# Four output tiles accumulated together, later adjacency lots, and filler matmuls in a graph transformer layer

### Which function is being tuned?

```python
xn = _layernorm(x)
x = x + gnn(xn) + mix(xn)        # both read the same xn
x = x + ffn(_layernorm(x))

# gnn: a sparse matrix times a dense one
support = xn @ weight
out = segment_sum(support[src] * edge_vals[:, None], dst, 1250) + bias
# mix: attention over 8 heads with 32 slices each
q = softmax(x_mid @ Wq, -1); k = softmax(x_mid @ Wk, -2); v = x_mid @ Wv
out = (q @ (k^T v)) @ W_out + b_out
# ffn: pools all nodes, picks 2 of 8 experts, applies both to all nodes
aw = softmax(x @ attn_w + attn_b, axis=1); pooled = sum(x * aw, axis=1)
gates = softmax(pooled @ gate_w + gate_b)          # the best two, normed
h = gelu(x @ w1[e] + b1[e]); eo = gelu(h @ w2[e] + b2[e])
out = sum_e g[e] * eo
```

### Which lines change?

Fourteen lots stand beside the tiles 3 to 9 of the projections, and eleven behind them. The output tiles 0 to 3 are accumulated together in four banks, one row group after the other (`first_outs(k)`), with the remaining lots, the softmax and the small products between the row groups; ScalarE and VectorE round each row group for the four tiles at once (`round_rows`, `rest_rows`). The tiles 4 to 9 follow one at a time as before. The value products (`product_vo`) stand around the last turn of `q`. The check whether edges are missing from the lots is made before the eleven late lots; the late lots and their rows take one of two matrices in DRAM by its result. The transposes of the normalised tiles (`turn_x2`) come in other places. Between the last output tile and the experts stand 33 matmuls whose result is not used (`keep_busy`).

```diff
-    SLOTS = [0, 0, 0] * 3 + [1, 1, 1] * (T - 3) + [1, 1, 1, 1, 0, 0]
+    SLOTS = [0, 0, 0] * 3 + [0, 1, 1] + [1, 0, 1] * (T - 4) + [1] * 11
+    LOTS_BEFORE = sum(SLOTS[:3 * T])
+    G = 4
...
+            pe.wait_ge(S("w_out_in"), 16)
+            product_vo(0)
+            turn_q(T - 2)
+            product_vo(1)
             wait_free(pe, "k_max_t")
...
+            product_vo(2)
+            product_vo(3)
             wait_free(pe, "k_max_b")
...
+            def first_outs(k):
+                pe.wait_ge(S("rows_lo"), k + 1)
+                wait_drained(pe, ("support", k))
+                hi, lo = rows_hi[ROW_SLOT[k]], rows_lo[ROW_SLOT[k]]
+                for m in range(G):
+                    if k == 0:
+                        wait_free(pe, ("out", m))
+                    cols = slice(P * m, P * m + P)
+                    mm(pt(("out", m))[:], hi[:, cols], sup_hi[:, k, :], start=(k == 0), stop=False)
+                    mm(pt(("out", m))[:], hi[:, cols], sup_lo[:, k, :], start=False, stop=False)
+                    last = mm(pt(("out", m))[:], lo[:, cols], sup_hi[:, k, :], start=False, stop=False)
+                last.then_inc(S("rows_done"), 1)
+
+            first_outs(0)
+            LOTS_IN = {(0, 3): 0, (0, 7): 1, (1, 1): 2, (1, 4): 3, (1, 7): 4, (1, 9): 5}
...
+            first_outs(1)
+            adj_signal(slot_groups(3 * T + 6))
             turn_kxn(0)
...
+            first_outs(2)
+            adj_signal(slot_groups(3 * T + 7))
...
+            adj_signal(slot_groups(3 * T + 8))
+            first_outs(3)
...
+            adj_signal(slot_groups(3 * T + 9))
+            first_outs(4)
+            adj_signal(slot_groups(3 * T + 10))
+            for k in range(5, T):
+                first_outs(k)
...
+            TURNS = {G: [0], G + 1: [1, 2], G + 2: [3, 4], G + 3: [5], G + 4: [6]}
+            for m in range(T):
+                if m >= G:
+                    wait_free(pe, ("out", m))
+                    pe.wait_ge(S("a_lo"), m - G + 1)
+                    out_rows(m)
+                if m == T - 1:
+                    turn_x2(T - 3)
+                    turn_x2(T - 2)
+                pe.wait_ge(S("q_lo"), m + 1)
...
+            def keep_busy(n):
+
+                for i in range(n):
+                    mm(pt("pooled")[:], sup_hi[:, 0, 0:P], sup_hi[:, 0, :], start=True, stop=True)
+
+            wait_free(pe, "pooled")
+            keep_busy(8)
+            turn_x2(T - 1)
+            keep_busy(2)
...
             end(nc.tensor.transpose(pt("score_max")[0:1, 0:P], neg[:, 2 * T:2 * T + 1], ident[:]), "score_max")
+            keep_busy(1)
...
             end(mm(pt("score_b")[:, 0:1], ones[0:1, :], tiny[0:1, 1:2], start=True, stop=True), "score_b")
+            keep_busy(4)
...
             end(last, "gates")
+            keep_busy(18)
...
+            def round_rows(k):
+                if k == 0:
+                    act.wait_ge(S("rows_whole"), 1)
...
+                if k >= 7:
+                    act.wait_ge(S("rows_done"), {7: 4, 8: 6, 9: 7}[k])
+                act.wait_ge(S(f"adj_in{k}"), 16)
+                cp(rows_hi[ROW_SLOT[k]][:], AT[:, k, 0:G * P]).then_inc(S("rows_hi"), 1)
...
+            def rest_rows(k):
+                v.wait_ge(S("rows_hi"), k + 1)
+                tt(rows_lo[ROW_SLOT[k]][:], AT[:, k, 0:G * P], rows_hi[ROW_SLOT[k]][:].bitcast(F32), ALU.subtract
+                   ).then_inc(S("rows_lo"), 1)
...
+            RESTS = {0: [G + 1], 2: [G + 2], G: [G + 3], G + 1: [G + 4], G + 2: [G + 5]}
+            RESTS_Q = {0: [G], 1: [G + 1], 2: [G + 2], G: [G + 3], G + 1: [G + 4], G + 2: [G + 5]}
+            TURNED = {2: [0], G: [1, 2], G + 1: [3, 4], G + 2: [5], G + 3: [6], G + 4: [7, 8]}
```

More of the change, by code:

```diff
@@ L42, in build @@
     NG = NB // Q
-    IW = 160
+    IW = 250
     EP = 125
@@ L260, in rows_read @@
             last = lambda k: min(P * (k + 1), N) - 1
-            at = lambda k: max(last(k) // (RB * Q) + 2, sum(SLOTS[:3 * T]) if k >= FREE else 0)
-            return [k for k in range(T) if at(k) == g]
-        EARLY = [k for g in range(NG) for k in rows_read(g)]
+            return [k for k in range(T) if last(k) // (RB * Q) + 2 == g]
+        READ_EARLY = [k for g in range(LOTS_BEFORE) for k in rows_read(g)]
+        READ_LATE = [k for k in range(T) if not any(k in rows_read(g) for g in range(NG))]
         def slot_groups(k):
@@ L375, in _, with send_lots @@
             sp.dma_start(gb_row[:], gate_b.rearrange("(o e) -> o e", o=1)).then_inc(S("gate_in"), 16)
[L377 to L395, removed]
+            def send_lots(lots, source):
+                for g in lots:
+                    wait_drained(sp, ("adj", g))
+                    for a, b in STAGE_PARTS:
+                        sp.dma_start(adj_blocks[g * Q:g * Q + Q, a:b].rearrange("b q l -> q b l"),
+                                     stage[a:b, g % 3]).then_inc(S(f"adj_out{g % 3}"), 16)
+                    for k in rows_read(g):
+                        if k == FREE:
+                            sp.wait_ge(S("rows_done"), 2)
+                        if k > FREE:
+                            sp.wait_ge(S("at_pad"), 2)
+                        for i in range(3):
+                            if g - 2 - i >= 0:
+                                sp.wait_ge(S(f"adj_out{i}"), 32 * ((g - 2 - i) // 3 + 1))
+                        sp.dma_start(AT[:, k, 0:N], source(k, P)).then_inc(S(f"adj_in{k}"), 16)
+            send_lots(range(LOTS_BEFORE), lambda k, rows: adj[P * k:P * k + rows, :])
             sp.wait_ge(S("missing_known"), 1)
@@ L398, in _ @@
             with sp.If(missing != 0):
+                for i in range(3):
+                    sp.wait_ge(S(f"adj_out{i}"), 32 * ((LOTS_BEFORE + 2 - i) // 3))
                 sp.dma_start(rep_src, as_list(src)).then_inc(S("list_in"), 16)
@@ L412, in _ @@
             sp.sem_inc(S("rows_whole"), 1)
+            wait_filled(sp, ("support", T - 1))
+            sp.dma_start(w_in_sb[:], w_in.rearrange("(c p) n -> p c n", p=P)).then_inc(S("w_in_in"), 16)
+            whole = sp.value_load(missing_i[0:1, 1:2], min_val=0, max_val=1)
+            of_whole = lambda k, rows: both[bass.ds(whole, 1)][:, P * k:P * k + rows, :].rearrange("o r n -> (o r) n")
+            send_lots(range(LOTS_BEFORE, NG), of_whole)
+            for k in READ_LATE:
+                rows = min(P, N - P * k)
+                lots = (P * k + rows - 1) // (RB * Q) + 1
+                for i in range(3):
+                    sp.wait_ge(S(f"adj_out{i}"), 32 * ((lots + 2 - i) // 3))
+                sp.dma_start(AT[0:rows, k, 0:N], of_whole(k, rows)).then_inc(S(f"adj_in{k}"), 16)
             sp.dma_start(aw_b[:], attn_w.rearrange("d o -> (d o)").partition_broadcast(P)).then_inc(S("gate_in"), 16)
@@ L590, in project @@
                 end(last, use)
[L592 to L618, removed]
@@ new lines, in _ @@
+            for t in range(T):
+                if t == 2:
+                    turn_edges()
+                adj_signal(slot_groups(3 * t))
+                wait_drained(pe, ("x_t", t))
+                wait_free(pe, ("support", t))
+                if t == 0:
+                    pe.wait_ge(S("w_gnn_lo"), C)
+                if t + 1 < T:
+                    turn_x(t + 1)
+                project(("support", t), t, w_gnn_hi, w_gnn_lo, True)
+                if t == 5:
+                    wait_free(pe, "covered")
+                    pe.wait_ge(S("covered"), 1)
+                    end(mm(pt("covered")[0:1, 0:1], covered[0:GR, :], ones[0:GR, 0:1], start=True, stop=True),
+                        "covered")
+                adj_signal(slot_groups(3 * t + 1))
+                wait_free(pe, ("qk", t))
+                if t == 0:
+                    for m in range(C):
+                        wait_drained(pe, ("w_qk", m))
+                    wait_drained(pe, "b_qk")
+                    pe.wait_ge(S("pick_b"), 3)
+                mm(pt(("qk", t))[:], pick_b[:], b_parts[:], start=True, stop=False)
+                project(("qk", t), t, w_qk_hi, w_qk_lo, False)
+                adj_signal(slot_groups(3 * t + 2))
@@ L627, in _ @@
             end(last, "k_max_t")
[L628 to L632, removed]
+            pe.wait_ge(S("missing_known"), 1)
+            wait_drained(pe, ("adj", LOTS_BEFORE - 1))
+            wait_drained(pe, ("adj", LOTS_BEFORE - 2))
+            missing = pe.value_load(missing_i[0:1, 0:1], min_val=-NE, max_val=NE)
+            with pe.If(missing != 0):
+                with pe.Fori(0, FB * EC) as n:
+                    pe.wait_ge(S("rep_hot"), n + 1)
+                    mm(bank[0][:, 0:FSPAN], rep_row[0:EP, :], rep_col[0:EP, :], start=True, stop=True).then_inc(S("rep_done"), 1)
+            with pe.Else():
+                pe.nop()
+            product_vo(2)
+            product_vo(3)
             wait_free(pe, "k_max_b")
@@ L717, in _, with out_rows @@
                 end(last, ("z", h))
+            adj_signal(slot_groups(3 * T + 9))
```

(137 more changed lines are left out.)

276 lines of the change are left out of this document (105 added, 171 removed).

### What does the profiler show before the change?

The page is one execution under the profiler, slowest core; times in us unless marked ns, Lnnn a source line. Parts: engine busy times, 40 slices in busy tenths (PEclk is TensorE's granted clock), DMA queues, the critical chain, the costliest instruction groups (busy, mean ns, idle before and its releaser), DMA issues.

```text
span 332.0 us, 5437 instructions
## 1 busy us (share of the span) xinstructions
PE 289.9 (87%) x2091; PEld 227.9 (69%) x2091; DVE 231.5 (70%) x479; ACT 142.6 (43%) x253; POOL 14.2 (4%) x33
## 2 busy tenths in 40 slices
PE   0999959969999948998989999999995399999994
PEld 0887748857787825455848888888883278878882
DVE  4788999979999957913346777777776325535775
ACT  0533412434324334313232567777763148744432
POOL 5071000000000001000000000000000000000000
PEclk9999998999999978999999999999997569999998
DMA  7940002576999992849700000000000270000222
GB/s 240 377 137 23 0 0 50 80 150 118 151 114 155 123 152 35 209 88 288 289 0 2 0 0 3 0 0 3 0 0 0 74 244 0 2 0 32 96 98 87
DMA packets 43945, 28.37 MB, mean 85 GB/s; under 512 B 34644, under 2 KB 36079, under 8 KB 43919
## 3 DMA queue, kind: packets, MB, share of 16 engines
q1 hardware_dynamic: 42095, 26.45, 36.4%
q10 hardware_dynamic: 1344, 1.18, 1.2%
q0 software_dynamic: 480, 0.39, 0.5%
HBM read 19.20 MB, written 8.81 MB: 84 GB/s over the span
## 4 chain that ended last, share of the span: by engine, by line
PE 65%; DVE 16%; DMA 10%; ACT 3%; issue 2%; SPq 2%; DVEq 0%; ACTq 0%
PE bank L777 9%; DMA adjacency<-stage 8%; PE bank L800 8%; PE bank L690 7%; PE bank L692 7%; PE bank L691 7%; PE bank L644 5%; PE bank L588 4%; PE bank L571 3%; PE bank L535 2%; SPq L380 1%; PE bank L631 1%; DVE stats L1034 1%; DVE hot_space L1150 1%; PE bank L740 1%
## 5 line engine op out<-in xcount | busy, mean ns | idle before, releaser
L690 PE MATMUL bank<-sup_hi,a_hi 128*128 128x512 f32 x100 | 39.9, 399 | 0.5 <-DVE a_lo L1293 0.5
L692 PE MATMUL bank<-sup_hi,a_lo 128*128 128x512 f32 x100 | 39.1, 391 | 0.0
L691 PE MATMUL bank<-sup_lo,a_hi 128*128 128x512 f32 x100 | 38.9, 389 | 0.0
L811 ACT COPY stage<-bank 125x500 f32<-125x500 f32 x25 | 14.4, 577 | 44.5 <-PE bank L571 35.1
L571 PEld LDWEIGHTS bank<-hot_space 128*128 128x128 bf16 x750 | 21.5, 97 | 13.8 <-issue 13.6
L571 PE MATMUL bank<-hot_space 128*128 128x50 bf16 x750 | 23.5, 185 | 7.1 <-DVE hot_space L1150 7.0
L1150 DVE TENSOR_TENSOR hot_space<-hot_space,wgt_b 128x1500 bf16<-128x1500 bf16 x25 | 23.3, 933 | 0.0
L690 PEld LDWEIGHTS bank<-sup_hi,a_hi 128*128 128x128 f32 x100 | 18.8, 188 | 4.4 <-issue 0.9
L921 ACT CAST a_hi<-adj_space 128x1280 fp32r<-128x1280 f32 x9 | 11.4, 1267 | 24.4 <-PE bank L740 23.5
L692 PEld LDWEIGHTS bank<-sup_hi,a_lo 128*128 128x128 f32 x100 | 18.8, 188 | 4.0
L691 PEld LDWEIGHTS bank<-sup_lo,a_hi 128*128 128x128 f32 x100 | 18.8, 188 | 3.6
(11 more groups left out here) (255 smaller groups left out, 646.2 us busy)
## 6 DMA issues: line engine op xcount, KB each, us to landing
adj_space<-adjacency SPq DMA_DIRECT2D x9, 625.0 KB, 7.3
adjacency<-stage SPq DMA_DIRECT2D x25, 218.8 KB
x_sb<-in_x SPq DMA_DIRECT2D x10, 256.0 KB, 8.1
out_y<-x_a SPq DMA_DIRECT2D x7, 256.0 KB
w_in_t<-in_w_in_turned ACTq DMA_DIRECT2D x1, 1024.0 KB, 8.3
adj_space<-in_L_gnn_weight SPq DMA_DIRECT2D x4, 256.0 KB, 7.5
adj_space<-in_L_mix_W_out SPq DMA_DIRECT2D x1, 1024.0 KB, 7.5
w_in_sb<-in_L_mix_W_in SPq DMA_DIRECT2D x1, 1024.0 KB, 7.8
```

The lines of the kernel that those rows point to most:

```text
L690: mm(pt(("out", m))[:], hi, sup_hi[:, k, :], start=(k == 0), stop=False)
L691: mm(pt(("out", m))[:], hi, sup_lo[:, k, :], start=False, stop=False)
L692: mm(pt(("out", m))[:], lo, sup_hi[:, k, :], start=False, stop=False)
L811: cp(out_ap, in_ap).then_inc(drained[turn[use][0]], 1)
```

### What were the times without the change?

| | before |
|---|---|
| median of three runs | 338.15 us |
| the profiled execution's own time | 333.73 us |
| its span in the profile | 332.0 us |
| mean granted TensorE clock | 0.954 |
| TensorE matmul busy | 289.9 us, 87% |
| VectorE busy | 231.5 us, 70% |
| ScalarE busy | 142.6 us, 43% |
| largest share of the chain that ended last | TensorE 65%, VectorE 16%, DMA 10% |

### Did it help?

Change in run time: -5.9%.

The changed kernel took 316.47 us (median of 4 runs, 316.09 to 318.29), beside 337.08 us for the kernel before (334.21 to 338.2): a ratio of 0.9406, 95% interval 0.9366 to 0.9447. The changed kernel took nearly the same both times; the kernel before did not, and what made it some 6 us slower in the first comparison no run here shows.

A forecast was written before the change was run, and what follows sets the result against it. From the projections to the first output tile, TensorE and VectorE together were taken to set the pace. Terms 7 + 5 + 4 - 6 - 2 + 4 = 12 us, or a little more with overlap, gave 324 us, range 312 to 334 us.

The forecast's parts named there:

- overlap: Over the whole kernel: the terms sum to 12 us, or a little more where the stages overlap.
- Seven lots out of the projections: In the projections: taking seven lots away saves about 1 us per lot, 7 us.
- the stretch of 6.00 us: In the projections: a stretch said to hold three lots, with VectorE busy 5.97 of 6.00 us and TensorE 5.26.
- after which TensorE alone sets the pace: In the projections: with seven lots fewer, a 7 us saving, VectorE no longer paces the stage beside TensorE.
- The fuller stretch behind the projections: Behind the projections: value products and first rows fill the softmax wait and keep the clock, saving 5 us.
- covered waits: Behind the projections: matmuls of three further output tiles cover waits for rows and eviction, perhaps 4 us.
- the returning lots: Behind the projections: the seven lots come back later and cost some 6 us of TensorE time.
- the products fill the wait for the softmax of q: Behind the projections: value products, with the first rows, fill TensorE's 3.97 us softmax wait; part of a 5 us saving.
- VectorE was to cost 2 us: After the four tiles: VectorE, close to full, normalises ten tiles behind only six tiles of matmuls, giving back 2 us.
- The fillers were to hold the clock: Before the experts: filler matmuls hold the clock, which stood at 0.50 there, and return about 4 us.
- The 18 last ones fit into the wait for weights: Before the experts: the last 18 fillers fit into the weight wait; given as reason for the 4 us return.

### Why was the prediction right, and which terms missed?

The prediction said 324 us, from 312 to 334 us, as a sum of terms with 12 us between them. That sum gives 326.15 us from 338.15 us; the other 2 us it put down to overlap. The kernel went from 337.08 to 316.47 us, and from 330.63 to 317.58 us in a second comparison. The mechanism was right in the main; the terms missed by 0.75 to 1.5 us each, in both directions, and that these misses cancel is luck.

**The main cause is the new order of TensorE's work behind the projections: four output tiles accumulated together give it work while rows, lots (50 rows of the adjacency each) and softmax are still under way.** With the lots at late places the piece from the last projection to the last output tile took 148.76 us with output tiles one after the other (idle 13.1 us, granted clock 0.94), and 131.34 us in the changed kernel (idle 2.8 us, clock 1.00). In time: late lots without the joint tiles, with the weight load put early, took 338.91 us, 2.4% more than the kernel before; the joint tiles with the lots at their old places took 321.16 us, 3.5% less than it; both together 317.58 us, 4.1% less. Moving the value products and adding the fillers, without joint tiles, changed nothing (330.44 against 330.63 us), though that placement left the wait for the softmax of q at 4.5 us. "Joint tiles" here includes the rounding by row groups and the places of the value products, of the last turn of q and of other small operations; these were not taken apart. With the lots at their old places 2.9 us of the 5.2 us of idle time saved stood at the softmax of q, ahead of the first row group, and 2.3 us behind it, so not all of the gain is due to the joint accumulation itself.

- Seven lots out of the projections were to save 7 us. With the lots put back the projections took 89.95 us, without them 82.20 us: 7.75 us. The sum was right, its make-up was not: up to the start of the fourth tile of the projections 3.5 us were saved (25.44 us against 21.89 us), where TensorE had waited 2.16 us for the operands of the first lot, and 4.2 us over the other tiles. The reading behind it was loose too: the stretch of 6.00 us that was said to hold three lots holds two lots of TensorE's. The step "after which TensorE alone sets the pace" failed: TensorE still waited 0.4 to 0.7 us for the one-hot operands of seven of the fourteen lots, 4.2 us in all, and in the projections 52 of the 82 us of the chain that ended last are VectorE's, 19 us TensorE's.
- The fuller stretch behind the projections was to give 5 us, covered waits 4 us, and the returning lots to take 6 us. The joint tiles gave 7.5 us with the lots at their old places, against 9 us forecast, and the lots took 4.8 us back: 2.7 us net against 3 us forecast. That the products fill the wait for the softmax of q held only together with the rest: moved in the kernel before, TensorE still waited 4.51 us for it, and most of them ran at half clock.
- VectorE was to cost 2 us, with ten tiles to normalise behind six tiles of matmuls. Beside the output tiles it cost nothing: TensorE was busy without a gap from 182.0 to 235.5 us, though VectorE was busy 9.38 of 10 us in a stretch of it. At the end it did: VectorE began to add the last tile to x 0.63 us after the tile's last matmul, and 0.04 us after it in the kernel before. The changed kernel without its fillers took 81.68 us from the last output tile to the end, 0.97 us more than the kernel before (80.71 us). So the term was 0.6 us by this delay, and at most about 1 us by the piece.
- The fillers were to hold the clock and return 4 us. Beside the changed kernel without them (81.68 us for the last piece) they returned 2.9 us in the first trace (78.83 us) and 1.0 us in the second (80.73 us). "The 18 last ones fit into the wait for weights" failed: the clock fell to 0.72 while they ran, they took 5.97 us, and the first expert matmul started 1.23 us behind the first cast of its weights instead of 0.56 us; in the second trace they took 6.45 us and it started 1.72 us behind. What they give is the first expert chunk at full clock, 3.2 us instead of 5.8 us.

By the traces these terms come to 7.75 + 2.66 - 0.97 + 2.85 = 12.3 us, beside 12 forecast; with the second trace of the changed kernel to 9.7 us. The rest of the 17.6 us between the first two traces is 1.5 us that the projections shortened with the lots at their old places too, for which no run gives the reason, and a start that was 3.84 us earlier, 2.61 us of it by the pace of 32 matmuls in code that the change leaves alone. The forecast started from 338.15 us; the kernel before took only 330.87 and 330.63 us in the two later comparisons, while the changed kernel took nearly the same time in both of its own. So the terms add up to about the sum that was forecast, and the time fell below the forecast mostly because the starting point was high: from 330.7 us the same step of 14 us leads to 316.7 us.

The Trainium skill's page "Perfetto Trace Analysis", section "Optimization Strategy", says that a kernel whose most-contended engine changes over time may gain by interleaving its regimes. This case agrees: TensorE's idle time behind the projections fell from 9.1 to 2.8 us. The same page, in "Identifying the Most-Contended Engine", warns that TensorE's matmul busy share is a poor measure of what is left; here the kernel before with the value products moved and the fillers added is busy 89% instead of 87% and takes the same time.

Left open: whether the late lots give a measurable time on top of the joint tiles (321.16 and 317.58 us were taken on two chips, and the intervals of their ratios overlap; the 2.9 us are from traces), what the joint accumulation gives without the moved small operations, and why the kernel before took some 6 us more in the first comparison than in the two others.

### What carries over to other kernels?

Where the first of several equal accumulations waits for inputs that arrive in pieces, grow several of them together in free banks, one input piece at a time: each piece then brings several times the matmuls, and a late piece stops less (here one wait of 1.23 us). With that in place it can pay to move the making of the pieces out of a stage that it slows (2.9 us here, by the traces); alone, that move cost more behind than it saved ahead (14.8 us against 6.8 us). Matmuls put in to hold the clock should end before the wait that they fill: when the clock falls nevertheless, they take longer and stand in the way of the real work.

### What did the runs show of the hardware that was not expected?

The pace of TensorE at the start differed between executions of the same code. In the kernel before, 32 small matmuls took 6.45 us; in the same kernel with the value products moved and the fillers added, whose code is the same up to there, 3.84 us, and the projections began 3.91 us earlier. The two lines, of the timelines of TensorE, first of the kernel before:

```profile
16.33 6.45 PE L535 MATMUL bank<-two_qk,w_in_t 128*128 128x128 f32 x32
```

and of that other one:

```profile
14.83 3.84 PE L535 MATMUL bank<-two_qk,w_in_t 128*128 128x128 f32 x32
```

The window 16 to 18 us of the kernel before shows a granted clock of 1.00, so here the durations tell of the pace and the clock column does not. All four traces of the changed kernel and of kernels made from it started early, and of the four of the kernel before and of kernels made from it only one did; whether that is more than chance stays open. The 32 matmuls took 3.84 us in each of the five early traces and 6.34 to 6.50 us in the three late ones. The Trainium skill's page "TensorE: Matmul & The Clock Gate", section "What's actually happening", describes two levels of the clock, the lower one the default, and a point of rising that varies from run to run. The two durations, at a ratio of 1.7, would fit that; the granted clock of 1.00 in this window does not, so no run here shows that this is the reason.

Back-to-back fillers did not guard the clock. In the kernel with the joint tiles and the old places of the lots it fell too, with TensorE busy 6.46 of 8.70 us in the window before (the view of windows):

```profile
238.30:247.00 8.70, 6.46 (x27) 4.72 (x27) 6.09 (x17) 4.15 (x7) 0.00 (x0) 0.84 0.01 2
247.00:251.00 4.00, 3.68 (x20) 3.04 (x21) 1.80 (x13) 0.39 (x3) 0.00 (x0) 0.50 0.00 0
251.00:255.50 4.50, 4.50 (x14) 3.53 (x13) 1.50 (x4) 2.04 (x5) 0.00 (x0) 0.61 0.78 246
```

There the 18 last fillers took 7.15 us, and the experts began at 255.51 us, 17.2 us behind the last output tile, against 14.9 us in the first trace of the changed kernel, 15.1 us in the changed kernel without fillers, and 14.1 us in the kernel before, which has none either.
